# A new order on four engines, the key mix in two weight matrices, and a residual made out of PSUM

### Which function is being tuned?

```python
x = x + layernorm(attn(layernorm(x)))      # masked softmax over the 10 offsets, then W_proj, b_proj
x = x + layernorm(ffn(layernorm(x)))

# ffn, with x_prev the row before (zero for the first)
xr = mu_r * x + (1 - mu_r) * x_prev
xk = mu_k * x + (1 - mu_k) * x_prev
r = sigmoid(xr @ W_r)
k = xk @ W_k
out = r * (square(relu(k)) @ W_v)
```

### Which lines change?

- VectorE makes `x1 = at_ps * rstd + x_res` in four instructions of 128 columns per batch; ScalarE's `yn = y * rstd` and GpSimd's addition are gone.
- The weights `wk_cur` and `wk_prev` hold the mix; the key matmul of a batch reads `xe` in one product with `wk_cur` and three with `wk_prev`. ScalarE's `xm` and VectorE's mix are gone.
- `prob` is [position, offset] with the offsets innermost; the arithmetic is the same.
- All four engines have a new order in the loop, and orders of their own before and after it. Semaphores of q*k and of the value products are split by batch.

```diff
-        prob = sb("prob", [P, NO, P + PAD])
+        prob = sb("prob", [P, P + PAD, NO])
...
-                nc.vector.tensor_reduce(total[:, HALVES[h]], prob[:, :, HALVES[h]].rearrange("p o t -> p t o"), AX.X, ALU.add)\
+                nc.vector.tensor_reduce(total[:, HALVES[h]], prob[:, HALVES[h], :], AX.X, ALU.add)\
...
-                    last = nc.tensor.transpose(sc_ps[:, w, :], prob[:, n, a:a + P], ident)
+                    done = nc.tensor.transpose(sc_ps[:, w, :], prob[:, a:a + P, n], ident)
...
+            def residual1(pair, s):
+
+                q, par = pair
+                dve.wait_ge(coef_ready["ln3"], nth(pair, s))
+                dve.wait_ge(x_kept[par], q * 16 + 16)
+                for j in range(NJ):
+                    last = nc.vector.scalar_tensor_tensor(x1[par][s][:, j, :], at_ps[s][:, j, :], rstd["ln3"][:, s, j:j + 1],
+                                                          x_res[par][:, s, j, :], ALU.mult, ALU.add)
+                last.then_inc(x1_ready, 1)
...
             def ffn_keys(pair, s):
-                pe.wait_ge(xk_ready, nth(pair, s))
-                if s:
-                    pe.wait_ge(u_ready, before(pair, s))
-                nc.tensor.matmul(ff_ps[:, :, :], wk_t[:, :], xk[s][:, :], start=True, stop=True).then_inc(kk_ps, 1)
+                pe.wait_ge(xe_ready, nth(pair, s))
+                nc.tensor.matmul(ff_ps[:, :, :], wk_cur[:, :], xe[s][:, 2:2 + T], start=True, stop=False)
+                for p0, blocks, before_col in ((0, 1, 2 + P * (NJ - 1)), (1, 1, 1), (2, NJ - 2, 2 + P)):
+                    last = nc.tensor.matmul(ff_ps[:, p0:p0 + blocks, :], wk_prev[:, :], xe[s][:, before_col:before_col + P * blocks],
+                                            start=False, stop=p0 == 2)
+                last.then_inc(kk_ps, 1)
```

The new order of VectorE in the loop:

```diff
             def slot(f, b, c):
...
+                score_products(b, 0, 0)
+                score_products(b, 0, 1)
+                score_products(b, 0, 2)
+                statistics_x(f, 0)
+                score_products(b, 1, 1)
+                residual1(c, 0)
+                score_products(b, 1, 2)
+                score_products(b, 1, 0)
+                residual1(c, 1)
+                subtract_max(b, 0)
+                subtract_max(b, 1)
+                invert_sum(b, 0)
+                invert_sum(b, 1)
+                statistics_x(f, 1)
+                gate(c, 0)
+                value_products(b, 0, 0)
+                value_products(b, 1, 0)
+                value_products(b, 0, 1)
+                value_products(b, 1, 1)
+                statistics_u(c, 0)
+                gate(c, 1)
+                statistics_u(c, 1)
```

More of the change, by code:

```diff
@@ L161, in attention_ffn_block @@
         k_ps, k_ready, q_done, v_ps, v_ready = sem("k_ps"), sem("k_ready"), sem("q_done"), sem("v_ps"), sem("v_ready")
-        qk_ready = sem("qk_ready")
+        qk_ready = [sem(f"qk_ready{s}") for s in range(2)]
         scores_ready = sem("scores_ready")
@@ L192, in pairs, with count @@
             return q * 2 + (par + 1)
[L194 removed]
+        def count(pair, each, rank):
             q, par = pair
[L197 removed]
+            return (2 * q + par) * each + rank
         def halves(pair, h):
@@ L204, in attention_ffn_block, with schedule @@
         first = (0, 0)
-        def schedule(engine, begin, slot):
+        second, seventh, eighth = (0, 1), (PAIRS // 2 - 1, 0), (PAIRS // 2 - 1, 1)
+        def schedule(engine, begin, slot, end):
             begin()
@@ L211, in schedule @@
                 slot((q, 1), (q, 0), (q - 1, 1))
-            last = PAIRS // 2 - 1
-            slot(None, (last, 1), (last, 0))
-            slot(None, None, (last, 1))
+            end()
         def pos(j):
@@ L356, in begin @@
                   .then_inc(first_coef, 1)
-                slot((0, 1), first, None)
+                coef1(second)
+                normalize_probabilities(first, 0)
+                normalize_probabilities(first, 1)
+                value_products(first, 0, 3)
+                value_products(first, 0, 0)
+                value_products(first, 0, 5)
+                value_products(first, 0, 4)
+                value_products(first, 0, 2)
+                value_products(first, 0, 1)
+                value_products(first, 1, 3)
+                value_products(first, 1, 4)
+                value_products(first, 1, 1)
+                value_products(first, 1, 0)
+                value_products(first, 1, 2)
+                value_products(first, 1, 5)
+                coef3(first, 0)
+                coef2(first, 0)
+                coef3(first, 1)
+                coef2(first, 1)
+                normalize_probabilities(second, 0)
             def coef2(pair, s):
@@ L441, in slot @@
[L441 to L451, removed]
+                normalize_probabilities(b, 1)
+                coef1(f)
+                value_products(b, 1, 1)
+                value_products(b, 0, 0)
+                value_products(b, 0, 4)
@@ new lines, in slot @@
+                value_products(b, 0, 1)
+                value_products(b, 0, 5)
+                value_products(b, 0, 2)
+                value_products(b, 0, 3)
+                coef4(c, 0)
+                value_products(b, 1, 0)
+                coef4(c, 1)
+                value_products(b, 1, 2)
+                value_products(b, 1, 4)
+                value_products(b, 1, 3)
+                value_products(b, 1, 5)
+                coef3(b, 0)
+                residual2(c, 0)
+                coef2(b, 0)
@@ new lines, in slot, with end @@
+                coef3(b, 1)
+                residual2(c, 1)
+                coef2(b, 1)
+                normalize_probabilities(f, 0)
+            def end():
+                normalize_probabilities(eighth, 1)
+                value_products(eighth, 0, 0)
+                value_products(eighth, 0, 2)
+                value_products(eighth, 1, 2)
+                value_products(eighth, 0, 1)
+                value_products(eighth, 1, 1)
+                value_products(eighth, 1, 0)
+                coef4(seventh, 0)
+                coef3(eighth, 0)
+                residual2(seventh, 0)
+                coef2(eighth, 0)
+                coef3(eighth, 1)
+                coef2(eighth, 1)
+                coef4(seventh, 1)
+                residual2(seventh, 1)
+                coef4(eighth, 0)
+                coef4(eighth, 1)
+                residual2(eighth, 0)
+                residual2(eighth, 1)
@@ L453, in _ @@
+            schedule(pool, begin, slot, end)
         @block.vector
@@ L506, in begin @@
                 prepare_projection()
-                slot((0, 1), first, None)
+                score_products(first, 0, 1)
+                score_products(first, 0, 2)
+                score_products(first, 0, 0)
+                statistics_x(second, 0)
+                score_products(first, 1, 1)
+                score_products(first, 1, 2)
+                score_products(first, 1, 0)
+                statistics_x(second, 1)
+                subtract_max(first, 0)
+                subtract_max(first, 1)
+                invert_sum(first, 0)
+                invert_sum(first, 1)
+                prepare_bias_rows()
+                value_products(first, 1, 0)
+                value_products(first, 0, 0)
+                value_products(first, 0, 1)
+                value_products(first, 1, 1)
             def stats(n, pair, s, src):
@@ L566, in value_products, with value_products_moved @@
                 q, par = pair
-                if n == 0 and s == 0:
-                    dve.wait_ge(probT_ps, pairs(pair))
+                dve.wait_ge(probT_ps, pairs(pair))
                 for m in PV_DVE[n]:
[L570 to L586, removed]
+                    done = value_direct(par, s, m)
+                done.then_inc(pv_dve[s], 1)
+            def value_products_moved(s, n):
+                dve.wait_ge(probT_ready, nth(eighth, s))
+                value_single(nc.vector, 1, s, PV_POOL[n]).then_inc(pv_dve[s], 1)
+            def residual1(pair, s):
[6 more added lines that the diff above has]
+                last.then_inc(x1_ready, 1)
             def gate(pair, s):
@@ new lines, in slot, with end @@
+                statistics_u(c, 1)
+            def end():
+                score_products(eighth, 0, 2)
+                score_products(eighth, 0, 1)
+                score_products(eighth, 0, 0)
+                score_products(eighth, 1, 1)
+                residual1(seventh, 0)
+                score_products(eighth, 1, 2)
+                score_products(eighth, 1, 0)
+                residual1(seventh, 1)
+                subtract_max(eighth, 0)
+                subtract_max(eighth, 1)
+                invert_sum(eighth, 0)
+                invert_sum(eighth, 1)
+                gate(seventh, 0)
+                value_products(eighth, 0, 1)
+                value_products(eighth, 1, 0)
+                value_products_moved(0, 3)
+                value_products_moved(0, 4)
```

(262 more changed lines are left out.)

334 lines of the change are left out of this document (46 added, 288 removed).

### Where does the old version spend its time?

How to read it: one execution, slowest core, us unless ns; L and a number is a source line. 1 busy time by engine, 2 the same in 40 slices (tenths; PEclk the granted TensorE clock), 3 DMA queues, 4 the chain that set the end, 5 groups by cost and what they waited for, 6 DMA issues and landing times.

```text
span 333.7 us, 6625 instructions
## 1 busy us (share of the span) xinstructions
PE 287.3 (86%) x2181; PEld 219.0 (66%) x2181; DVE 269.1 (81%) x693; ACT 242.6 (73%) x686; POOL 247.1 (74%) x347
## 2 busy tenths in 40 slices
PE   6899799799987999789978998799978997897750
PEld 6547777398745885578637874588457864797640
DVE  5898968889889898989889888989798978791141
ACT  1312357977898689976897789869997689658961
POOL 6100994589986998599868998699859986696514
PEclk9999999989999999999999999999999999999995
DMA  7110003000310011100310031001010011000101
GB/s 173 79 65 0 2 0 130 0 1 2 128 48 18 0 63 63 63 0 0 126 63 0 0 126 55 8 0 63 0 63 0 1 65 63 3 0 3 63 0 63
DMA packets 7217, 13.33 MB, mean 40 GB/s; under 512 B 1312, under 2 KB 2080, under 8 KB 7200
## 3 DMA queue, kind: packets, MB, share of 16 engines
q1 hardware_dynamic: 5216, 8.85, 7.6%
q10 hardware_dynamic: 1984, 4.26, 3.6%
HBM read 4.72 MB, written 4.19 MB: 27 GB/s over the span
## 4 chain that ended last, share of the span: by engine, by line
POOL 52%; ACT 17%; PE 11%; DVE 11%; issue 6%; DMA 1%; POOLq 1%; DVEq 0%; ACTq 0%
POOL pv L238 27%; POOL ln_rstd L327 8%; ACT xn L748 5%; POOL prob L384 5%; ACT xn L659 4%; POOL x L401 3%; DVE total L560 2%; PE sc_ps L870 2%; ACT yn L662 2%; ACT yn L739 2%; POOL ln_rstd L370 2%; PE at_ps L894 2%; DVE qk L542 2%; DVE xk L583 2%; POOL ln_rstd L362 2%
## 5 line engine op out<-in xcount | busy, mean ns | idle before, releaser
L542 DVE SCALAR_TENSOR_TENSOR qk<-q_ps,b_col,k_sb 128x512 f32<-128x512 f32 (+2 forms) x192 | 102.2, 608 | 12.2 <-PE q_ps L857 12.2
L238 POOL TENSOR_TENSOR pv<-probT,v_sb 128x512 f32<-128x512 f32 (+2 forms) x118 | 98.5, 870 | 2.3 <-ACT probT L699 2.3
L894 PEld LDWEIGHTS at_ps<-ident,pv 128*128 128x128 f32 x640 | 72.4, 141 | 18.3 <-issue 9.0
L894 PE MATMUL at_ps<-ident,pv 128*128 128x128 f32 x640 | 80.7, 273 | 1.7 <-POOL pv L238 1.7
L384 POOL TENSOR_TENSOR prob<-prob,inv 128x640 f32<-128x640 f32 x16 | 24.7, 1545 | 30.5 <-DVE inv L563 30.2
L229 DVE TENSOR_TENSOR pv<-sc_ps,v_sb 128x512 f32<-128x512 f32 x64 | 40.0, 677 | 2.1 <-PE sc_ps L879 1.7
L870 PE MATMUL sc_ps<-qk,head_sum 128*32 128x512 f32 (+1 forms) x384 | 38.4, 526 | 1.1 <-DVE qk L542 1.1
L362 POOL TENSOR_TENSOR ln_rstd<-ln_var,minus_half 128x4 f32<-128x4 f32 x16 | 16.3, 1018 | 22.5 <-ACT xn L748 22.5
L659 ACT ACTIVATE un<-u,ln_shift,ln_rstd 128x128 f32<-128x128 f32 x64 | 26.4, 485 | 8.8 <-POOL ln_shift L378 8.8
L916 PE MATMUL xk_ps<-wr_cur,xe 128*128 128x128 f32 x128 | 26.4, 290 | 4.7 <-ACT v_sb L689 3.9
L327 POOL TENSOR_TENSOR ln_rstd<-ln_veps,minus_half 128x4 f32<-128x4 f32 (+1 forms) x23 | 28.4, 1233 | 1.8
(11 more groups left out here) (103 smaller groups left out, 605.8 us busy)
## 6 DMA issues: line engine op xcount, KB each, us to landing
x_sb<-in_L_attn_x SPq DMA_DIRECT2D x16, 256.0 KB, 2.8
x_res<-x_sb ACTq DMA_DIRECT2D x8, 512.0 KB, 2.9
out<-o_sb SPq DMA_DIRECT2D x7, 512.0 KB, 2.8
out<-o_sb SPq DMA_DIRECT2D x2, 256.0 KB, 2.0
w_qkv<-in_L_attn_W_qkv SPq DMA_DIRECT2D x1, 192.0 KB, 3.9
w_proj<-in_L_attn_W_proj SPq DMA_DIRECT2D x1, 64.0 KB, 3.9
bp_all<-in_L_attn_b_proj ACTq DMA_DIRECT2D x1, 64.0 KB, 5.3
w_ffn<-in_L_ffn_W_r SPq DMA_DIRECT2D x1, 64.0 KB, 4.7
```

The source lines that it names most:

```text
L238: last = eng.tensor_tensor(pv[s][:, n, js:js + blocks, :].rearrange("p j (h d) -> p (j h) d", d=DH), probT[s][:, w, jt * H:(jt + blocks) * ...
L542: last = nc.vector.scalar_tensor_tensor(qk[s][:, n, jt, pt], q_ps[:, jt, pt], b_col[:, 0:1], k_sb[s][:, js, ps], ALU.add, ALU.mult)
L894: last = nc.tensor.matmul(at_ps[s][:, jt, :], pv[s][:, m, js, :], ident2[:, P - a:2 * P - a], start=start and m == groups[n][0] and jt == ...
```

### What were the times without the change?

| what | value |
|---|---|
| median of 3 runs | 335.4 us |
| the profiled execution | 335.49 us |
| its span in the profile | 333.7 us |
| TensorE busy | 287.3 us, 86% |
| VectorE busy | 269.1 us, 81% |
| GpSimd busy | 247.1 us, 74% |
| ScalarE busy | 242.6 us, 73% |
| mean granted clock of TensorE | 0.983 |

### Did it help?

The edit saved 3.6% of the run time.

The kernel takes 323.98 us (median of four runs, 322.31 to 324.12) against 335.41 us for the kernel before on the same chip: a ratio of 0.964, with a 95% interval of 0.960 to 0.968. The profiled execution took 324.12 us with a span of 322.3 us.

What follows compares the result with a forecast made beforehand. TensorE's 35.2 us of work was to bound the slot at 35.2 to 35.4 us, 0.8 less: some 5.5 us over seven slots, plus 1.5 to 2 us at the ends, giving 328.5 us, range 320 to 338.

Steps and rivals of the forecast that it cites:

- A chain that goes round the engines sets the slot before: Loop of the kernel before: no single engine bounds it; a chain of waits round the engines sets the 36.1 us slot.
- TensorE at 35.2 us of work then sets the slot: Loop after the change: added key columns, 2.2 us a slot, bring TensorE to 35.2 us, above the chain, so it bounds.
- The chain gets 2.5 us shorter, 33.6 us: Loop's chain: one addition, yn, xm and mix go, 3.9 us; a residual of 1.4 us comes; 33.6 us a slot.
- The layout of prob is neutral: Softmax probabilities: placing the offsets innermost in prob was taken to neither gain nor lose time.
- Ahead of the loop and behind it 1.5 to 2 us: Outside the loop, before and after it: the shorter chain should give 1.5 to 2 us.
- The strongest way to the other side: TensorE keeps its waits, 36.7 us a slot: Loop: 1.5 of TensorE's 3.1 us of waits stay atop 35.2; kernel near 339 us; no own chance, slower overall 0.19.

### Why the prediction had the time right and the bound wrong

The forecast was 328.5 us, 320 to 338, faster. The time is 324.0 us: direction and range hold, and the gain is 11.4 us for a forecast of 6.9.

**Main cause.** The slot of the kernel before, 36.1 us, was set by a ring (a chain of waits that closes on itself once a slot) and not by any engine's sum of work: TensorE, the busiest, was busy 32.7 us of it. The ring ran through one addition on GpSimd, ScalarE's yn (the attention output times its rstd) and xm (the scaled copy for the key mix) and VectorE's mix; some 23 us of it were a run of GpSimd's other work. The new operations take those links out and the new order closes a shorter ring of 34.9 us; both are needed. The new operations in the old order give 331.4 us, the old operations in the new order 378.7 us, both together 324.0 us. With x1 alone made as before (yn on ScalarE, the addition on GpSimd) the new kernel takes 353.3 us, with the key mix alone undone 354.4 us. These two are prices in the new order, with the operation put back at one chosen place; they do not add up and do not say what each change gave in the old order. Six slots of 1.2 us less give 7.1 us, the step from the first pair's transposes of the probabilities to the second pair's, 30.9 us for 35.3, gives 4.3, and the two ends together nothing.

**"A chain that goes round the engines sets the slot before": right.** The chain of waits of the kernel before has one addition, one yn, one xm and one mix in a slot. In the new order, x1 made the old way makes yn and the addition of both batches links (29 us), and the mix put back makes xm and both mixes links (30 us, in part by a lower clock).

**"TensorE at 35.2 us of work then sets the slot": wrong, and this was the step the number rested on.** With the three added key products of each batch left out, TensorE has 1.74 us less to do in a slot, and the slot stays at 34.9 us and the kernel at 324.1. The added products fall into stretches in which TensorE would wait for ScalarE anyway. Work taken out of TensorE's unbroken stretch was not tried. What sets the slot is a ring: 22.1 us of unbroken TensorE work and 12.8 us of ScalarE, VectorE and one transpose. Leaving out ScalarE's two squares of 0.63 us, of which one is a link, brought the kernel to 321.0 us, though ScalarE is busy only 27 us a slot. The sum came out near the measured slot by luck. It was also mis-sized: the added products take 0.87 us a batch from start to start, not 1.1, as busy time counts the modelled ends of matmuls; TensorE's busy time in a slot went from 32.7 to 33.8 us, not from 33.0 to 35.2.

**"The chain gets 2.5 us shorter, 33.6 us": the size was off.** The slot became 34.9 us. The removed links were subtracted from the old ring, but a ring that loses links stops being the longest. What was left was another ring, whose links (two exponentials, relu and square, the variance, gate and value products) the prediction had not added up.

**"The layout of prob is neutral": wrong.** With the offsets outermost again the new kernel takes 329.6 us, so the layout is worth 5.6 us, half of the whole gain. It shortens the sum on VectorE from 1232 to 789 ns and the scaling on GpSimd from 1545 to 1289 ns, and the path of the probabilities holds one of a slot's two sums and both scalings, some 1.0 us; with the old durations TensorE waits 0.76 us a slot for them and the slot is 0.6 us longer, with the new ones it does not wait. That most of it counts is a matter of this order, in which two rings are nearly as long as each other (34.9 us, and 34.5 us through the softmax, the slot with the squares left out, where the key products of one batch are links). The Trainium skill (SBUF — State Buffer, "Door 1: The DMA port swizzle", its note on cachelines) says that accesses to SBUF that leave their 16-byte line at each element pay for it, so that a step of up to four fp32 elements is free. By that rule the sum gains, whose step was 192 elements and is one, and the transposes' weight loads lose, whose step was one element and is ten. The traces agree on both: the sum got shorter, as above, and the weight loads went from 141 to 207 ns. TensorE's transposes took 284 ns for 277, so little of the longer loads shows. The scaling on GpSimd has no step in its reads of `prob` in either layout, and its gain stays open.

**"Ahead of the loop and behind it 1.5 to 2 us": wrong in its parts.** Ahead of the first pair's transposes of the probabilities 1.2 us are gained, behind the last pair's 1.3 us are lost. The step from the first pair's to the second pair's, which the prediction counted as one slot more, gives 4.3 us. With the new operations in the old order it takes 34.0 us, with all old operations in the new order 35.4 us; in the new kernel it takes 34.5 us with x1 alone made as before, 31.6 us with the key mix alone undone and 31.8 us with the layout alone undone. So it needs the new order and x1 on VectorE together, and the key mix has little to do with it.

**"The strongest way to the other side: TensorE keeps its waits, 36.7 us a slot": did not happen.** TensorE's idle time in a slot, 3.5 us before (36.13 less 32.67 busy), became 1.1 us (34.89 less 33.80). That is not far from the 1.5 us that this rival let stay, but it came on top of 33.8 us of work and not of 35.2. The price of this rival, 339 us, lay above the range that the prediction gave itself, and left out the 1.5 to 2 us that it counted for the ends.

### What carries over to other kernels?

When work moves between engines in a software pipeline, list the rings, each with its links and its length, and not the busy sums: an engine at 97% can have slack where the new work lands, and one at 77% can hold the link that counts. Subtracting links from the longest ring gives only a lower bound of the new slot; the next ring has to be added up too. To find out whether the busiest engine sets the time, take work from it and then from a link of the chain on an idler engine, and compare. The Trainium skill (Perfetto Trace Analysis, Optimization Strategy) has one look for the gaps of the chosen engine and for the semaphore that ends each; here that leads to ScalarE's links, as TensorE's waits of 0.64 us for ScalarE's copy of the values and of 0.36 us for its normalized x1 show.

### What did the runs show of the hardware?

- A wait of TensorE can be paid twice, when the clock falls behind it. With the key mix undone, TensorE sat idle for 1.97 us; the granted clock, 1.00 before, was 0.64 in the next two microseconds and 0.51 in the two after them (0.51 is close to the lower of its two levels, 1.2 of 2.4 GHz). Eight products took 1.91 us there, for 1.06 us in the kernel after, and two of 512 columns 1.80 us for 1.02. That is 1.6 us in a slot that was 4.7 us longer (39.6 for 34.9), so in this slot a third of the cost is the clock and not the links. The slots of this run with one such fall took 38.8 to 39.6 us, two with two falls 40.4 and 40.5 us.
- The scaling of the probabilities on GpSimd takes 1289 ns with the offsets innermost and 1545 ns with them outermost. Both read `prob` without a step; the factor is repeated along the inner dimension in one and along the outer in the other. Why the duration differs was not tested.
